# Expert rows added onto X by accumulating GpSimd transfers for seven of eight tiles

### Which function is being tuned?

```python
router_w = jnp.sum(jax.nn.one_hot(top_i, n_exp, dtype=top_w.dtype) * top_w[..., None], axis=-2)
h = jax.nn.relu(jnp.einsum('bsd,efd->bsef', tgt, W1) + b1)
o = jnp.einsum('bsef,edf->bsed', h, W2) + b2
tgt2 = jnp.einsum('bsed,bse->bsd', o, router_w)
y = _layer_norm(tgt + tgt2, gamma, beta)   # x = _layernorm(x + y) follows
```

### Which lines change?

For tiles 0 to 3 and 5 to 7, ScalarE copies the tile of X into `zb` (`lay_rows`), and GpSimd issues two transfers that add the two sets of rows into it (`add_rows`). The second waits for the first to land, since both add to the same bytes. VectorE waits for the second and only takes the statistics. Tile 4 keeps the loads by SyncE and the two additions. GpSimd, no longer SyncE, waits for the sends that these transfers read.

```diff
+        def laid(t):
+            return t + 1 - (t > EARLY)
...
             for j in range(NUS[0], NU):
                 load_unit(j)
-                if j == FIRST_FINAL + 4:
-                    for n in range(EARLY_UNITS - OD, EARLY_UNITS):
-                        sent_by(sp, n)
-                if 0 <= j - FIRST_FINAL - 4 < EARLY:
-                    load_rows(j - FIRST_FINAL - 4)
             for t in range(EARLY - 1):
                 store_tile(t)
             for n in range(NU - OD, NU):
                 sent_by(sp, n)
-            for t in range(4, T - 1):
-                load_rows(t)
-            store_tile(EARLY - 1)
-            load_rows(T - 1)
-            for t in range(4, T):
+            load_rows(EARLY)
+            for t in range(EARLY - 1, T):
                 store_tile(t)
...
             def add_beta(t):
-                pool.wait_ge(y_summed, t + 1)
+                if t == EARLY:
+                    pool.wait_ge(y_summed, 1)
+                else:
+                    pool.wait_ge(x_laid, laid(t))
...
+            def add_rows(t, a):
+                if a == 0:
+                    pool.wait_ge(x_laid, laid(t))
+                else:
+                    pool.wait_ge(yrow_in[t % 4], 16 * (2 * (t // 4) + 1))
+                first = B * P * a + NT * t
+                pool.dma_start(zb[t % 4], ys[first:first + NT, :].rearrange("(b p) d -> p b d", p=P), accum_op=ALU.add
+                               ).then_inc(yrow_in[t % 4], 16)
...
+                if j == FIRST_FINAL - 3:
+                    for n in range(EARLY_UNITS - OD, EARLY_UNITS):
+                        sent_by(pool, n)
+                t, n = divmod(j - FIRST_FINAL + 3, FINAL_STEP)
+                if 0 <= t < EARLY and n < 2:
+                    add_rows(t, n)
                 t, n = divmod(j - FIRST_FINAL + 1, FINAL_STEP)
                 if 0 <= t < EARLY and n == 0:
                     center(t)
                 if 0 <= t < EARLY - 1 and n == 2:
                     finish(t)
+            for n in range(NU - OD, NU):
+                sent_by(pool, n)
             finish(EARLY - 1)
+            for a in range(2):
+                for t in range(EARLY + 1, T - 1):
+                    add_rows(t, a)
             center(4)
+            add_rows(T - 1, 0)
             center(5)
+            add_rows(T - 1, 1)
             center(6)
...
+            def lay_rows(t):
+                if t >= 4:
+                    act.wait_ge(stored[t % 4], 16)
+                act.copy(zb[t % 4], X[:, TB * t:TB * t + TB, :]).then_inc(x_laid, 1)
...
+                t, n = divmod(j - FIRST_FINAL + 5, FINAL_STEP)
+                if 0 <= t < EARLY and n == 0:
+                    lay_rows(t)
...
             unit_out(NU - 1)
+            for t in range(EARLY + 1, T - 1):
+                lay_rows(t)
             normalise_again(EARLY - 1)
+            lay_rows(T - 1)
             normalise(4)
...
             def sum_rows(t):
                 z = zb[t % 4]
-                dve.wait_ge(yrow_in[t % 4], 16 * 2 * (t // 4 + 1))
-                step(dve.tensor_tensor(z, z, yb[t % 4], ALU.add))
-                settle()
-                dve.tensor_tensor(z, z, X[:, TB * t:TB * t + TB, :], ALU.add).then_inc(y_summed, 1)
-                dve.wait_ge(y_summed, t + 1)
+                if t == EARLY:
+                    dve.wait_ge(yplain_in, 16 * 2)
+                    step(dve.tensor_tensor(z, z, yb[t % 4], ALU.add))
+                    settle()
+                    dve.tensor_tensor(z, z, X[:, TB * t:TB * t + TB, :], ALU.add).then_inc(y_summed, 1)
+                    dve.wait_ge(y_summed, 1)
+                else:
+                    dve.wait_ge(yrow_in[t % 4], 16 * 2 * (t // 4 + 1))
```

More of the change, by code:

```diff
@@ L430, in decoder_layer @@
         y_summed = ctx.enter_context(nc.semaphore("y_summed"))
+        x_laid = ctx.enter_context(nc.semaphore("x_laid"))
+        yplain_in = ctx.enter_context(nc.semaphore("yplain_in"))
         x2_beta = ctx.enter_context(nc.semaphore("x2_beta"))
@@ L600, in load_rows @@
                     sp.dma_start(buffer, ys[first:first + NT, :].rearrange("(b p) d -> p b d", p=P)
-                                 ).then_inc(yrow_in[n], 16)
+                                 ).then_inc(yplain_in, 16)
             def store_tile(t):
```

### Where does the old version spend its time?

The page is one execution under the profiler, slowest core; times in us unless marked ns, Lnnn a source line. Parts: engine busy times, 40 slices in busy tenths (PEclk is TensorE's granted clock), DMA queues, the critical chain, the costliest instruction groups (busy, mean ns, idle before and its releaser), DMA issues.

```text
span 741.9 us, 19348 instructions
## 1 busy us (share of the span) xinstructions
PE 597.7 (81%) x6294; PEld 520.4 (70%) x6308; DVE 564.0 (76%) x1708; ACT 476.1 (64%) x966; POOL 479.2 (65%) x655
## 2 busy tenths in 40 slices
PE   1588998889889668999999999998759799977500
PEld 0177787777779647888888888887648788865400
DVE  3899888988895587687887879788368666688775
ACT  3676887788764566677768777776326455554525
POOL 6267777777776375464687877783446766667753
PEclk9799999999999889999999999999889999999855
DMA  5711212111123433533311010000213233541141
GB/s 161 224 12 22 23 22 26 18 21 24 22 36 83 154 143 144 191 129 143 138 38 34 18 31 23 22 18 25 73 43 90 89 97 93 155 119 50 47 131 57
DMA packets 113106, 55.39 MB, mean 75 GB/s; under 512 B 70624, under 2 KB 103840, under 8 KB 113024
## 3 DMA queue, kind: packets, MB, share of 16 engines
q1 hardware_dynamic: 103984, 25.46, 15.3%
q10 hardware_dynamic: 4496, 19.02, 6.5%
q0 software_dynamic: 4544, 9.84, 3.8%
HBM read 21.25 MB, written 33.05 MB: 73 GB/s over the span
## 4 chain that ended last, share of the span: by engine, by line
PE 44%; DVE 29%; issue 12%; ACT 7%; POOL 3%; DMA 3%; DVEq 1%; SPq 1%; ACTq 0%; POOLq 0%
PE PS L1186 12%; PE PS L983 6%; DVE PS L1875 5%; PE PS L1094 5%; PE PS L1104 3%; PE PS L1272 2%; DVE W_raw L2226 2%; DMA W_raw<-in_L_ffn_W_dram 2%; DVE bn L1831 2%; PE PS L1289 2%; PE PS L1291 2%; PE PS L1274 2%; PE PS L1273 2%; PE PS L1290 2%; DVE PS L1879 1%
## 5 line engine op out<-in xcount | busy, mean ns | idle before, releaser
L983 PE MATMUL PS<-prod,ident 128*128 128x144 f32 x1024 | 137.1, 294 | 22.2 <-DVE hctx L1855 22.1
L983 PEld LDWEIGHTS PS<-prod,ident 128*128 128x128 f32 x1024 | 131.2, 195 | 31.0 <-issue 25.0
L755 POOL TENSOR_TENSOR prod<-prod,v 128x2048 f32<-128x2048 f32 x32 | 117.5, 3672 | 34.4 <-ACT prod L1383 34.4
L1186 PE MATMUL PS<-W_raw 128*72 128x128 f32 x1024 | 127.2, 278 | 7.5 <-issue 5.6
L1186 PEld LDWEIGHTS PS<-W_raw 128*72 128x72 f32 x1024 | 113.5, 145 | 12.8 <-issue 9.2
L2117 DVE TENSOR_REDUCE m<-PS 128x8 f32<-128x1024 f32 x64 | 77.9, 1218 | 38.9 <-PE PS L1104 38.9
L875 POOL DMA_INDIRECT ys<-W_raw,ids x78 | 77.7, 997 | 41.1 <-issue 17.4
L2226 DVE SCALAR_TENSOR_TENSOR W_raw<-PS,W_raw 128x512 f16<-128x512 f32 x78 | 51.7, 688 | 38.9 <-ACT W_raw L1605 38.9
L815 POOL DMA_INDIRECT xs<-Y,spot_u x64 | 63.7, 995 | 24.3 <-issue 14.8
L1875 DVE TENSOR_REDUCE PS<-pair_sq 128x128 f32<-128x1024 f32 x64 | 75.1, 1219 | 0.3
L1539 ACT ACTIVATE W_raw<-PS 128x1024 f32<-128x1024 f32 x64 | 65.8, 1028 | 11.1 <-PE PS L1104 11.1
(11 more groups left out here) (320 smaller groups left out, 1539.6 us busy)
## 6 DMA issues: line engine op xcount, KB each, us to landing
xs<-pad ACTq DMA_DIRECT2D x16, 1152.0 KB, 4.8
Y<-xs SPq DMA_DIRECT2D x39, 144.0 KB
W_raw<-ys SPq DMA_DIRECT2D x16, 256.0 KB, 3.5
W_raw<-in_L_ffn_W_dram SPq DMA_DIRECT2D x1, 2048.0 KB
shuffle<-hctx SPq DMA_DIRECT2D x32, 64.0 KB, 3.0
Y<-shuffle SPq DMA_DIRECT2D x32, 64.0 KB, 1.8
cs<-in_ctx_dram SPq DMA_DIRECT2D x8, 256.0 KB
out_dram<-W_raw SPq DMA_DIRECT2D x8, 256.0 KB, 2.3
```

Of the source, the lines that this page charges most:

```text
L755: pool.tensor_tensor(rows[:, :, 0:D].rearrange("p t (d h) -> p t d h", d=HD), a.broadcast_to((P, H, HD, H)), v.broadcast_to((P, H, HD, H)) ...
L983: last = pe.matmul(PS[:, 6, 0:TC], ident[:], prod2[:, i % 2, TC * t:TC * (t + 1)], start=(t == 0), stop=(t == H - 1))
L1186: last = pe.matmul(PS[0:HO, 7, a * P:(a + 1) * P], v_frame[:, i % 2, a, HO * n:HO * (n + 1)], PT[:, i % 2, 8 * a + n, :], start=(n == 0), ...
```

### What were the times without the change?

| | |
|---|---|
| median of 3 runs | 746.75 us (746.35 to 748.54) |
| profiled execution, its own time | 743.62 us |
| its span | 741.9 us |
| mean granted TensorE clock in it | 0.936 |
| busy: PE / VectorE / ScalarE / GpSimd | 597.7 / 564.0 / 476.1 / 479.2 us |
| chain that ended last | PE 44%, VectorE 29%, issue 12%, ScalarE 7%, GpSimd 3%, DMA 3% |

### What was predicted before the run?

The prediction took waits alternating between VectorE and ScalarE from about 656 us, and VectorE nearly alone from 709 us, as the bound. It summed 746.75 + 1.5 (early tiles) + 1.5 (end) = 749.75, about 750 us, range 743 to 757.

### Did it help?

Run time went up by 1.9%.

The changed kernel took 762.25 us (median of 10 runs, 758.73 to 764.51), the kernel before 747.70 us (10 runs, 745.27 to 751.21): ratio 1.0187, 95% interval [1.0161, 1.0212], so it is slower by 14.6 us. The profiled execution has a span of 760.5 us against 741.9 us. About 3 of those 18.6 us have nothing to do with the change: VectorE's rounding of an early unit starts at 555.03 against 551.98 us, long before the first changed instruction (ScalarE's copy of tile 0 at 636.90 us), and that lag is still the same at unit 28 (650.51 against 647.35 us). From there on 15.5 us are left, close to the timed 14.6.

A forecast was written before the change was run, and what follows sets the result against it.

The forecast's parts named there:

- What the additions are worth: VectorE, sums of seven tiles: about 1.44 us less per tile, 10 us in all, ending near 737 us if nothing else moved.
- The direction and its mechanism: Saving lost to VectorE's waits for second transfers, behind GpSimd's send early and in two dependent rounds late; slower 0.55.
- the landing: GpSimd's second transfer for an early tile: issue about 1.2 us, rows there some 3.5 us from its start, like a plain load.
- tile 3 taken for all four early tiles: Tiles 0 to 3: tile 3's rows 1.7 us late against 1.44 saved, nearer 0.8 us lost per tile if slower; +1.5 us taken.
- The end: Tiles 5 to 7 after the last send: VectorE does 4.3 us less but stands still about 6 us, +1.5 us.
- The inversion: GpSimd's inversion at 692.48 us, at tile 3, slips by half a microsecond, inside VectorE's wait for rows.
- ScalarE's copies: ScalarE's copies of X fit its idle time before normalising, above 2 us.
- The way to the other side: Transfers land within 2.3 us: early tiles gain 1 us each, the end 2 us, about 741 us; faster 0.25.

### Why was the prediction wrong?

The main cause of the measured 14.6 us: an accumulating transfer of 256 KB is dearer than a plain one, on GpSimd (1.43 against 0.80 us to issue) and until it lands (4.6 against 3.4 us from the start of the issue), and two of them in series stand ahead of each tile's statistics, so VectorE waits for rows. With the same transfers as plain copies the kernel took 747.45 us, ratio 1.0004 to the kernel before (interval 0.9971 to 1.0036).

The predicted 750 us (743 to 757) was 12 us too low. Its sum was built on the price of a plain load, and the kernel with plain copies shows what that price gives: it came out level with the kernel before, so a loss of some 3 us was a little high for it, and the whole miss lies in what the accumulation adds.

- **What the additions are worth.** The prediction took 1.44 us of VectorE per tile as almost wholly on the chain. Right in the main: without the additions and with SyncE's loads the kernel took 738.8 us, 8.8 us less than before, interval 4.0 to 12.2 us (eight tiles at 1.44 us would be 11.5).
- **The direction and its mechanism.** It said that the saving is lost to waits for the second transfer, behind a send on GpSimd, and at the end to two dependent rounds. Right: VectorE waited 19.5 us in all for rows of seven tiles. The size was not: the waits at the plain price (10.7 us in the kernel with plain copies) about cancel the saving, and only the accumulation turned that into a clear loss.
- **The step that failed: the landing, "some 3.5 us from its start, as a plain load of rows takes".** This was the term of the sum that was mis-sized. The price of SyncE's plain load was put on a transfer that adds to what its destination holds; a slower one was allowed for with half a microsecond per tile, with no row behind it, and the sum kept little of that. It measured 4.4 to 6.2 us, median 4.6, and the issue 1.43 us, not 1.2. A tile pays this twice, and each delay on GpSimd also holds back its sends and inversions. For the plain price the reading was good: tile 3's rows were forecast 1.7 us late, and with plain copies they were 1.8 us late; with accumulation they were 3.4 us late. The page "DMA: Bandwidth & Descriptors" of the Trainium skill, section "SWDGE vs HWDGE vs iDMA", states that a transfer with accumulation can only be issued from GpSimd; every accumulating one here is. By the fit in its section "Anatomy of one DMA — SWDGE (gpsimd) path", 2.0 us and the bytes over 436e3, an estimate for 256 KB is 2.6 us; measured from the start of the issue are 3.4 us plain and 4.6 us accumulating, and the measurement decides.
- **The second failed step: tile 3 taken for all four early tiles.** The prediction found rows 1.7 us late at tile 3, called the loss "nearer 0.8 us" per tile, and took +1.5 us for four tiles, though 4 x 0.8 is 3.2. In the changed kernel, counted from the point at which VectorE was free (its waits for the inversion and for the rows together), they were late by 6.9, 3.1, 4.5 and 3.4 us (with plain copies 4.4, 1.2, 0.9 and 1.8 us). At the plain price this step alone cost little, as those four make 8.2 us together against 4 x 1.7 = 6.8; with the accumulation they make 17.9. Tile 0 is the worst because its lead is shortest: its first transfer was issued at 649.55 us, 2.9 us before VectorE was free for its statistics, while tile 3's was issued 6.4 us before. Two landings and a send between them take 659.33 - 649.55 = 9.8 us at tile 0. The units ahead of tile 0 run 3.2 us apart, the later ones of the changed kernel 4.7 to 8.0 us, so the same place in the program gives less time there. The early tiles cost 12.4 us in the trace, and 7.0 us timed when they alone were changed (interval 3.7 to 11.6 us).
- **The end.** Predicted +1.5 us, 3.1 us in the trace, and 0.7 us less than before with plain copies; with tiles 5 to 7 alone changed the kernel took 4.7 us more than before. Tile 5's statistics began 10.5 us after the last send had landed, where 9.0 were predicted, tile 7's 22.1 us instead of 17.5: again the landing, in two dependent rounds. With the second set accumulated onto another buffer, with no wait for the first (the sum then lacks it), the kernel took 757.06 us, 11.5 us more than before on the same chip instead of 14.6; the intervals don't separate the two.
- **The inversion** slipped, as predicted, inside the wait for rows. But with the transfers issued two units sooner the rows came in time and VectorE waited 5.94 us for tile 0's inversion instead; the kernel took 758.09 us, still 12.5 us more than before on the same chip. GpSimd's queue was a second limit right behind the first, which the sum had not priced.
- **ScalarE's copies** were predicted to fit its idle time. Right: between the units they took 0.6 us each. At the end the last waited 4.9 us for a store, and was done at 730.2 us, before the next normalising at 734.6 us.
- **The way to the other side**, about 741 us if the transfers landed within 2.3 us as a send did, did not come: no transfer of rows by GpSimd landed under 3.1 us, plain ones included.

What stays open: how the loss divides between the longer issue and the longer flight, as plain copies take away both. Of the 1.2 us by which a landing comes later, 0.63 us is as long as the issue grew; what each would cost alone no run shows.

### What carries over to other kernels?

An addition moved into a transfer is paid for in latency and on the engine that issues it. Here it cost more than the additions were worth. Price it with the accumulating transfer's own issue and landing, not with those of a plain load on another queue, and multiply by the number that must follow each other on the same bytes. Count the lead at the place where the units ahead run fastest, and look at what else that engine owes in the same queue: issued sooner, the transfers here only moved the wait from the rows to the inversion.

### What did the runs show of the hardware?

A 256 KB transfer issued by GpSimd took 80 packets as a plain copy and 528 with accumulation, for the same bytes; its issue kept GpSimd 0.80 against 1.43 us, and it landed 3.4 against 4.6 us (medians of 14) after its issue began. Behind an accumulating issue of 1.44 us, GpSimd's next arithmetic instruction is recorded from 0.85 us after the issue's start (706.70 after 705.85 us), but it then takes 1.67 us where the same instruction elsewhere takes 1.05, and ends at 708.37 us, as if it had begun when the issue ended. So the overlap in the record wins no time. One such transfer kept the 16 DMA engines for about 2.2 us with accumulation and 0.9 us without, an estimate from the queue's share of the span. The mean granted TensorE clock of the units' stretch was 0.89 in the changed kernel against 0.97 before, so between the levels of 1.2 and 2.4 GHz and mostly at the upper one: TensorE was busy for 38.9 of 61.5 us there, against 37.6 of 49.1 us before, and stood idle while VectorE waited.
